# Attention output with V's high and low halves side by side in one matmul

### Which function is being tuned?

```python
# attention: 16 query heads, 4 key/value heads of 32 channels, causal, per sequence
q = rope(rms_norm(layernorm(x)));  k = rope(rms_norm(ctx));  v = ctx
attn = softmax(where(causal, q @ k.T / sqrt(32), -1e30))
x = x + (attn @ v) @ w_out.T
# feed-forward, 512 -> 2048 -> 512; inputs and weights quantized to fp8
# with one scale per block of 32 elements, and scaled back
h = silu(mx(layernorm(x)) @ mx(gate_w).T) * (mx(layernorm(x)) @ mx(up_w).T)
x = x + mx(h) @ mx(down_w).T
```

### What does the change do?

For each head, high P now meets a right-hand side of 66 columns, in which high V (33) and low V (33) lie side by side, and low P meets high V (33) as before, accumulated into the first 33 columns: eight matmuls a unit for twelve. VectorE adds the two halves of 33 columns by one sum over pairs into SBUF (`osum`); the reciprocal and the scaling read `osum` instead of PSUM. The output region starts at column 0 of its bank, 68 columns a head.

```diff
-        vpart = [[carve16(136)[:, 0:NK * KD].rearrange("p (g d) -> p g d", d=KD) for _ in range(2)]
-                 for _ in range(2)]
+        vboth = [carve16(NK * 68).rearrange("p (g d) -> p g d", d=68) for _ in range(2)]
+        vpart = [(both[:, :, 0:KD], both[:, :, KD:2 * KD]) for both in vboth]
...
+        osum = carve(NR * 34).rearrange("p (h d) -> p h d", d=34)[:, :, 0:KD]
...
-        o_ps = bk_qo[:, 352:352 + NR * 36].rearrange("p (h d) -> p h d", d=36)
+        o_ps = bk_qo[:, 0:NR * 68].rearrange("p (h d) -> p h d", d=68)
...
-                    vh, vl = vpart[((kc - 4) // 4) % 2]
+                    both = vboth[((kc - 4) // 4) % 2]
                     for n in range(NR):
-                        last = three(o_ps[:, n, 0:KD], tile[:, n, :], tile[:, NR + n, :],
-                                     vh[:, u, :], vl[:, u, :], True, True)
+                        pe.matmul(o_ps[:, n, 0:2 * KD], tile[:, n, :], both[:, u, 0:2 * KD],
+                                  start=n == 0, stop=False, skip_group_check=True)
+                        last = pe.matmul(o_ps[:, n, 0:KD], tile[:, NR + n, :], both[:, u, 0:KD],
+                                         start=False, stop=n == NR - 1, skip_group_check=True)
                     last.then_inc(o_ready, 1)
...
                 if unit(4):
+                    u = (kc - 4) % 4
+                    heads = ao[((kc - 4) // 4) % 2][:, u * P:(u + 1) * P].rearrange("p (h d) -> p h d", d=HD)
                     ge(v, o_ready, b + kc - 3)
                     ge(v, ao_ready, b + kc - 4)
-                    v.reciprocal(rsum.unsqueeze(2), o_ps[:, :, HD:KD]).then_inc(rsum_ready, 1)
-
-                if unit(4):
-                    u = (kc - 4) % 4
-                    ge(v, rsum_ready, b + kc - 3)
+                    v.tensor_reduce(osum, o_ps[:, :, 0:2 * KD].rearrange("p h (w d) -> p h d w", w=2), AX, ALU.add
+                                    ).then_inc(osum_ready, 1)
+                    ge(v, osum_ready, b + kc - 3)
+                    v.reciprocal(rsum.unsqueeze(2), osum[:, :, HD:KD]).then_inc(rsum_ready, 1)
                     if u == 0:
                         ge(v, aol_ready, b + kc - 4 - 4)
-                    v.tensor_tensor(ao[((kc - 4) // 4) % 2][:, u * P:(u + 1) * P].rearrange("p (h d) -> p h d", d=HD),
-                                    o_ps[:, :, 0:HD], rsum.unsqueeze(2).broadcast_to([P, NR, HD]), ALU.mult
+                        v.sem_inc(v_waited, 1)
+                    ge(v, rsum_ready, b + kc - 3)
+                    v.tensor_tensor(heads, osum[:, :, 0:HD], rsum.unsqueeze(2).broadcast_to([P, NR, HD]), ALU.mult
                                     ).then_inc(ao_ready, 1)
```

More of the change, by code:

```diff
@@ L100, in bass_xattn_ffn @@
         top = sb("top", [P, 2], F32)
-        spread_top = sb("spread_top", [P, P], F32)
         PQ, PK, PG, PC, PO, PU, PD = range(7)
         FQ, FK, FS, FV, FW, FO, FTH, FFL, FWO, FTMP = (fac[:, n:n + 1] for n in range(10))
-        AREA = 24700
+        AREA = 24828
         area = sb("area", [P, AREA], F32)
@@ L140, in bass_xattn_ffn @@
         xy = carve(C)
+        spread_top = xy[:, 0:P]
         xem = carve(C)
@@ L255, in bass_xattn_ffn @@
         o_ready = sem("o_ready")
+        osum_ready = sem("osum_ready")
         rsum_ready = sem("rsum_ready")
@@ L1043, in _ @@
             v.memset(half_neg[:], -0.5)
-            v.memset(spread_top[:], 1.0)
+            v.memset(spread_top, 1.0)
             for par in range(2):
```

### Where does the old version spend its time?

The page is one execution under the profiler, slowest core; times in us unless marked ns, Lnnn a source line. Parts: engine busy times, 40 slices in busy tenths (PEclk is TensorE's granted clock), DMA queues, the critical chain, the costliest instruction groups (busy, mean ns, idle before and its releaser), DMA issues.

```text
span 1415.0 us, 26020 instructions
## 1 busy us (share of the span) xinstructions
PE 1218.0 (86%) x7254; PEld 598.2 (42%) x7254; DVE 1137.8 (80%) x2233; ACT 732.4 (52%) x1541; POOL 1034.0 (73%) x964
## 2 busy tenths in 40 slices
PE   0133433899999999999999999999999999999997
PEld 0112222444444444444444444444444444444443
DVE  7897776788888888888888888888888888786553
ACT  1236565455555555555555555555555555552221
POOL 1457788578888888888888888888888878765552
PEclk9999955899999999999999999999999999999998
DMA  9725555365665555555655555555555566653222
GB/s 320 276 69 127 133 124 111 69 124 132 129 132 131 128 128 128 128 127 132 132 132 132 129 127 131 131 127 128 129 121 133 126 125 132 122 124 75 67 53 53
DMA packets 468342, 179.50 MB, mean 127 GB/s; under 512 B 431936, under 2 KB 436416, under 8 KB 467264
## 3 DMA queue, kind: packets, MB, share of 16 engines
q1 hardware_dynamic: 468288, 178.87, 54.7%
HBM read 57.15 MB, written 16.78 MB: 52 GB/s over the span
## 4 chain that ended last, share of the span: by engine, by line
POOL 31%; DVE 22%; issue 20%; PE 10%; ACT 10%; DMA 3%; SPq 2%; DVEq 1%; POOLq 1%; ACTq 0%
POOL area L781 8%; POOL area L796 6%; DVE area L917 3%; POOL area L807 3%; DVE area L915 3%; POOL area L829 2%; POOL area L827 2%; POOL area L812 2%; POOL area L831 2%; DVE area L891 2%; DVE area L901 2%; ACT area L699 1%; DVE bk_row L988 1%; DVE area L1006 1%; DVE area L909 1%
## 5 line engine op out<-in xcount | busy, mean ns | idle before, releaser
L659 ACT ACTIVATE bk_ht<-area 128x512 f32<-128x512 f32 x128 | 77.0, 602 | 292.7 <-POOL area L796 292.7
L781 POOL TENSOR_TENSOR area<-area 128x512 f32<-128x512 f32 x128 | 135.5, 1059 | 125.9 <-DVE area L917 125.8
L786 POOL TENSOR_TENSOR area<-area 128x512 f16<-128x512 f32 x128 | 148.1, 1157 | 100.7 <-ACT area L688 100.7
L607 PE MATMUL bk_acc<-down_t,area 128*128 128x512 f16 x512 | 195.3, 381 | 13.6 <-DVE area L909 7.5
L669 ACT ACTIVATE area<-area 128x128 f32<-128x128 f32 x512 | 162.3, 387 | 66.3 <-DVE area L897 66.3
L607 PE MATMUL bk_gate<-gate_t,area 128*128 128x512 f16 x512 | 194.8, 380 | 2.1 <-DVE down_t L1165 1.4
L608 PE MATMUL bk_acc<-down_t,area 128*128 128x512 f16 x512 | 195.1, 381 | 0.0
L609 PE MATMUL bk_acc<-down_t,area 128*128 128x512 f16 x512 | 194.9, 381 | 0.0
L608 PE MATMUL bk_gate<-gate_t,area 128*128 128x512 f16 x512 | 194.8, 380 | 0.0
L609 PE MATMUL bk_gate<-gate_t,area 128*128 128x512 f16 x512 | 194.6, 380 | 0.0
L607 PE MATMUL bk_up<-up_t,area 128*128 128x512 f16 x512 | 194.0, 379 | 0.0
(11 more groups left out here) (160 smaller groups left out, 2724.4 us busy)
## 6 DMA issues: line engine op xcount, KB each, us to landing
area<-in_x_dram SPq DMA_DIRECT2D x64, 256.0 KB, 3.0
area<-area SPq DMA_TRANSPOSE x576, 2.8
x_scratch<-area SPq DMA_DIRECT2D x32, 256.0 KB, 2.2
area<-x_scratch SPq DMA_DIRECT2D x32, 256.0 KB, 2.9
out_dram<-area SPq DMA_DIRECT2D x32, 256.0 KB, 2.2
gate_t<-in_L_ffn_gate_w_dram SPq DMA_DIRECT2D x4, 1024.0 KB, 10.5
area<-in_L_ffn_gate_w_dram SPq DMA_DIRECT2D x4, 1024.0 KB, 13.0
up_t<-in_L_ffn_up_w_dram SPq DMA_DIRECT2D x1, 4096.0 KB, 18.9
```

What stands on the lines that cost most here:

```text
L607: pe.matmul(dst, lhs_hi, rhs_hi, start=start, stop=False)
L781: nc.gpsimd.tensor_tensor(blocks(hd), blocks(yq[(c - 1) % 2]), spread(hm[(c - 1) % 2], NB), ALU.mult).then_inc(hd_ready, 1)
L786: nc.gpsimd.tensor_tensor(hdp[:, 1, :], hd, hdp[:, 0, :], ALU.subtract).then_inc(hlo_ready, 1)
```

### How fast was the old version?

| | before |
|---|---|
| median of 3 runs | 1417.6 us (1417.12 to 1418.49) |
| profiled execution | 1416.75 us, span 1415.0 us |
| TensorE matmul busy | 1218.0 us (86%) |
| VectorE busy | 1137.8 us (80%) |
| GpSimd busy | 1034.0 us (73%) |
| ScalarE busy | 732.4 us (52%) |
| mean granted TensorE clock | 0.973 |
| 300 to 1200 us, per 100 us | TensorE 99, VectorE 85 to 87, GpSimd 80 to 82, ScalarE 57 to 60 us busy; clock 1.00 |

### What did the forecast say?

It took the ring GpSimd, ScalarE, VectorE as the bound, about 36 us a row tile. VectorE's 0.5 us a tile, less schedule regain, gave 14 us over 28 tiles, other terms cancelling or nearly nothing: 1429 us, range 1407 to 1447.

### Faster or slower?

New time over old: 1.0062, so slower.

The changed kernel takes 1426.83 us (median of 4 runs, 1425.55 to 1427.63), the kernel before 1418.05 us in the same comparison: a ratio of 1.0062, 95% interval 1.0044 to 1.0079. It is slower by about 9 us.

A forecast was written before the change was run, and what follows sets the result against it.

The forecast's parts named there:

- The ring of GpSimd, ScalarE and VectorE: 300 to 1200 us: VectorE waits for ScalarE, ScalarE for GpSimd's rescaling; pace about 36 us a row tile, TensorE following.
- TensorE at 99 per cent: Rival, 300 to 1200 us: TensorE is the true pace, VectorE's sum fits its gaps; 1408 us, no separate chance given.
- The matmuls save at most 0.10 us a unit: TensorE, eight matmuls for twelve: 11 us over some 110 units if TensorE set the pace, nearly nothing behind the ring.
- The sum takes 430 ns, VectorE gets 0.7 us a unit: VectorE, each unit: 264 elements summed in 430 ns, plus 300 ns more for the scaling with two SBUF operands.
- The scaling's surcharge: VectorE's scaling of the heads: 300 ns more, as its two SBUF operands meet GpSimd's partly run instruction.
- A tile loses 0.5 us in the unit where VectorE runs through: Unit with L981: only 0.16 us of waiting a tile to give, so 0.5 us lost, less what the schedule regains.
- GpSimd's own delay is cancelled by returned TensorE time: Full stage: GpSimd's delay by the meetings and a little returned TensorE time were let cancel roughly; no size given.
- some 28 tiles: Full stage: the loss in the unit with L981, counted over 28 tiles, is 14 us.
- what the schedule was to regain: Unit with L981: an unsized deduction from the 0.5 us lost a tile.

The follow-up runs named there:

- the eight matmuls alone: Changed kernel's eight matmuls, VectorE as in the kernel before (no sum; high P with low V computed, not added): 1418.4 us, ratio 1.0013 to the kernel before.
- the sum in PSUM and a long reciprocal: Against the kernel with the sum's result in PSUM, the reciprocal is written 15 times over (60 elements for 4), no more instructions: 1431.26 us, ratio 1.0093.

### Why was the prediction right in its direction, and where its sum was not?

The change joined two of the three matmuls of each head and had VectorE add the halves into SBUF. The forecast was 1429 us; the measured loss is 9 us (1418.05 to 1426.83 us).

**The main cause is the scaling's second SBUF operand.** The scaling used to read PSUM and now reads the sum from SBUF; it meets GpSimd's instructions, which also use SBUF, and went from 292 to 498 ns. With the sum's result in PSUM and all else as changed, it took 292 ns again and the kernel 1420.8 us, 5 to 6 us less. The other way round, a scaling that reads a constant SBUF tile, without the sum, cost 6 us on top of the eight matmuls alone (1418.4 to 1424.6 us). In the full stage the cost goes with GpSimd's time: its instructions add up to 30.07 us a row tile for 29.90, and the usual tile takes 36.39 us for 36.24. The sum in PSUM gave VectorE 0.44 us a unit and left both as they were (29.92 and 36.24 us). The rest is the sum's own time, 2.4 us (1418.4 to 1420.8 us), most of it ahead of the full stage, and 1.7 us that the kernel with the eight matmuls alone was slower than before (1416.7 to 1418.4 us). The reason of those 1.7 us is open; the granted TensorE clock is not it, as executions at equal clock differ as much. The steps add up to more than 9 us, because in their comparison the kernel before took 1416.7 us.

- *The ring of GpSimd, ScalarE and VectorE sets the pace, not TensorE at 99 per cent.* Right. The eight matmuls alone left the tiles at 36.2 us and gave 1418.4 us; were TensorE the pace, 1408 us had been forecast. Within the ring it was GpSimd's time that the tile followed, and not VectorE's.
- *The matmuls save at most 0.10 us a unit.* Right: 0.30 to 0.22 us, and nothing of it reached the end.
- *The sum takes 430 ns, VectorE gets 0.7 us a unit.* Near: 423 ns and 0.635 us. The scaling's surcharge was put at 300 ns and was 206; it depends on where the scaling meets GpSimd's instruction, and without the sum in front of it it was 656 ns.
- *A tile loses 0.5 us in the unit where VectorE runs through, since only 0.16 us of waiting is there to give.* The term was mis-sized, and what it stood for was not the path: a tile lost 0.23 us, 5.5 us over the stage where 14 had been forecast. The idle column of the waits was read as all the slack. In that unit VectorE converts the feed-forward's input (128x512, two SBUF operands, L981 of the kernel before), and this instruction had been held inside its own duration by GpSimd; it fell from 1155 to 787 ns and took up another 0.37 us. The 0.44 us a unit of the sum in PSUM left the usual tile at 36.24 us, so what the usual tile did lose goes with GpSimd's time.
- *GpSimd's own delay is cancelled by returned TensorE time.* Wrong. No TensorE time came back: with the eight matmuls alone TensorE waited 15.2 us for the output addition where it had waited 7.5. GpSimd's delay is most of the tile's loss in the trace: its work reaches the fourth unit 0.18 us later, of 0.23 us for the tile.
- *The loss is that of the full stage, some 28 tiles.* Wrong. The stage in which the weights are prepared lost 4.6 us by its last weight part (253.2 to 257.8 us), and the first output addition came 5.9 us later. The first attention steps run interleaved there. With the sum in PSUM the last part came at 255.5 us. These are single profiles, and the kernel before alone spreads over 3.7 us from one execution to another.
- *The reckoning: 14 us over 28 tiles, hence 1429 us.* The terms as written give 1417.6 + 14 = 1431.6 us; what the schedule was to regain, 2.6 us, was not worked out.

So it is in part luck that 1429 us came near 1426.8, as two errors offset each other: the full stage lost 5.5 us and not 14, and a stage that had been left out lost 5.9 us.

### What carries over to other kernels?

Before moving an operand of a VectorE instruction from PSUM to SBUF beside a busy GpSimd, look for an instruction of the same size that has two SBUF operands already. Its duration tells how dear it can get: here 1025 ns, where the scaling came to 498 ns, or 948 ns when it started sooner after GpSimd's instruction. A result that must be stored anyway may stay in PSUM (here it saved 5 to 6 of 9 us). What such a meeting costs is read from the other engine too: here the tile followed GpSimd's busy time. Slack lies not only in the idle columns: an instruction far longer than others of its shape may be waiting inside its bar (here 1155 ns, and 690 ns where nothing held it). And when one engine is 99 per cent busy, ask which engine never waits for it; matmul time saved here was worth nothing.

### What did the hardware show unexpectedly?

- A 128x512 VectorE instruction with two SBUF operands that started 0.05 us ahead of GpSimd's took 0.69 us; 0.01 us after it, 1.70 us, and the row tile went from 36.3 to 37.3 us. So a small delay can cost 1 us or nothing, and the executions of the kernel nearest to this limit lay far apart: the one with the sum in PSUM and a long reciprocal took 1426.9 to 1434.1 us.
- A second sum in VectorE's loop body made each jump back cost 4.4 us where it had cost 0.3, with 82 packets on an instruction queue for 31. The kernel took 46 us more (1420.8 to 1466.8 us) for one more instruction of some 0.42 us a unit.
- Matmuls of 33 columns with their own weights started 25 ns apart; pairs of 66 and 33 columns 55 ns apart. If the 33 columns of a pair still take 25 ns, the 66 take about 30 ns, so 33 columns are nearly as dear as 66.
